# Attention's scores issued as four strips of 32 stationary columns

**Profiler page.** How to read it: one execution, slowest core, us unless ns; L and a number is a source line. 1 busy time by engine, 2 the same in 40 slices (tenths; PEclk the granted TensorE clock), 3 DMA queues, 4 the chain that set the end, 5 groups by cost and what they waited for, 6 DMA issues and landing times. The chain is left out here.

```text
span 3189.5 us, 57742 instructions
## 1 busy us (share of the span) xinstructions
PE 2930.0 (92%) x20896; PEld 2052.0 (64%) x20896; DVE 2261.5 (71%) x3172; ACT 1445.4 (45%) x2420; POOL 765.8 (24%) x833
## 2 busy tenths in 40 slices
PE   8969999999999998599699999999999995999998
PEld 4633333333333333255488888888888885999998
DVE  7977776777767774288678887788887883555554
ACT  4534766767667677000122233232332322565564
POOL 4530212121212122244222222222222220010111
PEclk9977999999999999565799999999999998999999
DMA  6783545454536360466534433344333344555663
GB/s 211 267 220 64 90 78 91 77 91 79 90 68 100 69 101 21 148 193 183 178 75 121 94 92 89 87 98 111 93 88 86 87 120 155 210 201 203 211 212 107
DMA packets 364918, 395.53 MB, mean 124 GB/s; under 512 B 19537, under 2 KB 316882, under 8 KB 354258
## 3 DMA queue, kind: packets, MB, share of 16 engines
q1 hardware_dynamic: 364754, 393.15, 48.5%
HBM read 224.01 MB, written 168.30 MB: 123 GB/s over the span
## 5 line engine op out<-in xcount | busy, mean ns | idle before, releaser
L637 DVE TENSOR_REDUCE att_mx<-att_row_ps 128x1 f32<-128x1024 f32 (+7 forms) x768 | 710.6, 955 | 280.3 <-PE att_row_ps L703 268.2
L599 ACT ACTIVATE att_probs<-att_col_ps 128x512 f32<-128x512 f32 (+3 forms) x1536 | 675.2, 492 | 352.1 <-PE att_col_ps L725 339.9
L1231 PE MATMUL disp_ring<-moe_phi,moe_xfT 128*128 (+1 forms) x4096 | 487.5, 278 | 31.8 <-ACT disp_kept L1194 27.0
L1231 PEld LDWEIGHTS disp_ring<-moe_phi,moe_xfT 128*128 128x128 f32 x4096 | 480.7, 194 | 51.2 <-ACT disp_kept L1194 35.0
L700 PE MATMUL att_row_ps<-att_k,att_q 96*128 96x512 bf16 (+3 forms) x1536 | 459.9, 343 | 54.1 <-DMA att_k<-parts 25.1
L725 PE MATMUL att_col_ps<-att_q,att_k 99*128 99x512 bf16 (+3 forms) x1536 | 455.9, 336 | 40.7 <-ACT att_probs L599 20.5
L1218 POOL TENSOR_TENSOR disp_probs<-disp_probs,disp_inverse 128x1024 f32<-128x1024 f32 x128 | 301.1, 2352 | 797.4 <-DVE disp_inverse L1147 797.4
L1245 PE MATMUL disp_slots_ps<-disp_xf,disp_probs 128*128 128x256 f32 x2048 | 466.6, 381 | 5.9 <-POOL disp_probs L1218 5.9
L1199 ACT ACTIVATE disp_probs<-disp_probs 128x1024 f32<-128x1024 f32 x128 | 135.3, 1057 | 741.9 <-DVE disp_probs L1131 741.9
L1245 PEld LDWEIGHTS disp_slots_ps<-disp_xf,disp_probs 128*128 128x128 f32 x2048 | 381.8, 191 | 54.1 <-POOL disp_probs L1218 6.9
L725 PEld LDWEIGHTS att_col_ps<-att_q,att_k 99*128 99x128 bf16 x1536 | 142.6, 98 | 359.3 <-issue 250.0
(11 more groups left out here) (114 smaller groups left out, 3856.1 us busy)
## 6 DMA issues: line engine op xcount, KB each, us to landing
logits<-disp_kept SPq DMA_DIRECT2D x128, 512.0 KB, 5.1
comb_rows<-logits SPq DMA_DIRECT2D x64, 1024.0 KB, 5.2
parts<-qkv_parts SPq DMA_DIRECT2D x64, 384.0 KB, 2.8
att_q<-parts SPq DMA_DIRECT2D x192, 128.0 KB, 5.0
att_k<-parts SPq DMA_DIRECT2D x192, 128.0 KB, 7.6
v_ones<-qkv_v_ones SPq DMA_DIRECT2D x16, 1024.0 KB, 5.5
att_v<-v_ones SPq DMA_DIRECT2D x32, 512.0 KB, 10.3
att_T<-att_o_sb SPq DMA_DIRECT2D x32, 512.0 KB, 3.2
```

What stands on the lines that cost most here:

```text
L599: ins = act.activation(probs[i][:, h, 0:width], col_ps[slot][:, 0:width], ACT.Exp, scale=float(HD) ** -0.5)
L637: ins = dve.tensor_reduce(dst, src, AX.X, ALU.max)
L1231: ins = pe.matmul(ring[slot][:, b, :], xfT[:, e, b * S + t * P:b * S + (t + 1) * P], phi_sb[:, e, bass.ds(c * P, P)], start=(e == 0), stop ...
```

**Timings so far.**

| what | value |
|---|---|
| profiled execution, its span | 3191.3 us, 3189.5 us |
| attention (value products, first and last start) | 284.1 to 1286.4 us |
| busy in 700 to 800 us: TensorE, its weight loads | 92.70 us (x690), 36.62 us (x687) |
| busy in 700 to 800 us: VectorE, ScalarE | 71.08 us, 68.86 us |
| granted TensorE clock there | 0.97 |
| row scores, L700 | x1536, 459.9 us busy |
| scores, L725 | x1536, 455.9 us busy |
| masks, L703 | x1024, 225.0 us busy |
| value products, L744 | x3072, 332.9 us busy |

**Computes.**

```python
qkv = Q @ W_packed + b_packed
q, k, v = jnp.split(qkv, 3, axis=-1)
qh, kh, vh = (heads(q), heads(k), heads(v))       # (8, 16, 1024, 16)
scores = jnp.einsum('bhqd,bhkd->bhqk', qh, kh) / scale
scores = jnp.where(causal, scores, -jnp.inf)
probs = jax.nn.softmax(scores, axis=-1)
attn = jnp.einsum('bhqk,bhkd->bhqd', probs, vh)
```

**Patch.** Each score, row score and mask matmul of 128 stationary columns becomes four matmuls of 32, each with its own weight load and its own 32 PSUM partitions; all four stream the same moving columns. The semaphore is raised by the last of the four. The value products are the same in other words, and the transpose of the shifts is left as it was.

```diff
+        def strip(j):
+
+            return slice(j * HPAD, (j + 1) * HPAD)
...
-                    dst = row_ps[slot][:, bank, 0:width]
                     diagonal = k0 + width == (qt + 1) * P
-                    ins = pe.matmul(dst, q_rows[g][0:SCORE_ROWS, h, qt * P:(qt + 1) * P], k_rows[g][0:SCORE_ROWS, h, k0:k0 + width],
-                                    start=True, stop=True)
+                    for j in range(QUAD):
+                        ins = pe.matmul(row_ps[slot][strip(j), bank, 0:width],
+                                        q_rows[g][0:SCORE_ROWS, h, qt * P + j * HPAD:qt * P + (j + 1) * HPAD],
+                                        k_rows[g][0:SCORE_ROWS, h, k0:k0 + width], start=True, stop=True, skip_group_check=True)
                     if diagonal:
-                        ins = pe.matmul(row_ps[slot][:, bank, width - P:width], identb[:, :], maskb[:, :],
-                                        start=False, stop=True, skip_group_check=True)
+                        for j in range(QUAD):
+                            ins = pe.matmul(row_ps[slot][strip(j), bank, width - P:width], identb[:, strip(j)], maskb[:, :],
+                                            start=False, stop=True, skip_group_check=True)
...
-                    pe.matmul(col_ps[slot][:, 0:width], k_rows[g][0:SCORE_ROWS + SHIFT_ROWS, h, kt * P:(kt + 1) * P],
-                              q_rows[g][0:SCORE_ROWS + SHIFT_ROWS, h, q0:q0 + width], start=True, stop=True
-                              ).then_inc(col_ready[slot], 1)
+                    for j in range(QUAD):
+                        ins = pe.matmul(col_ps[slot][strip(j), 0:width],
+                                        k_rows[g][0:SCORE_ROWS + SHIFT_ROWS, h, kt * P + j * HPAD:kt * P + (j + 1) * HPAD],
+                                        q_rows[g][0:SCORE_ROWS + SHIFT_ROWS, h, q0:q0 + width], start=True, stop=True,
+                                        skip_group_check=True)
+                    ins.then_inc(col_ready[slot], 1)
...
-                        ins = pe.matmul(o_ps[h * HPAD:(h + 1) * HPAD, first:HALF], v_ones[g][:, kt, h * HPAD:(h + 1) * HPAD],
+                        ins = pe.matmul(o_ps[strip(h), first:HALF], v_ones[g][:, kt, h * HPAD:(h + 1) * HPAD],
                                         probs[i][:, h, 0:width], start=(kt == 0), stop=last, skip_group_check=True)
```

**Estimate beforehand.** The prediction took TensorE to bound attention and summed 3191 - 74 (tiling changes removed) + 20 (masks) + 4 (returning waits) = 3141 us. It forecast 3140 us, range 3085 to 3250, with chance 0.55 for faster.

**Effect.** About level: a run takes 0.47% more time than it did.

The change made the kernel slower by half a per cent: 3207.54 us (median of 7 runs, 3200.52 to 3213.87) against 3192.08 us of the kernel before in the same runs, a ratio of 1.0047 (95% interval 1.0034 to 1.0060).

A forecast was written before the change was run, and what follows sets the result against it.

The forecast's parts named there:

- the price of the added instructions: Scores, rows and masks: 4096 pairs of load and matmul become 16384, hidden under 512-wide streams, charged only at masks, 20 us.
- 20 us at the masks: A mask has only 0.06 us to hide strip starts; 0.02 us more allowed for each of 1024 masks.
- TensorE bounds attention: In 700 to 800 us TensorE is busy 92.70 us, VectorE 71.08, ScalarE 68.86, so its losses between matmuls set the end.
- changing the tiling costs about 0.21 us around each of 384 sets of value products: Going to strips and back around each value-product set costs 0.21 us; removing it from 384 sets gains 81 us.
- 31 transposes take back 6: The transpose of the shifts stays untiled and pays the tiling change 31 times, 6 us, leaving about 74 us gain.
- 4 us of returning waits on ScalarE and VectorE: Both engines have room, but some of the gain in attention returns as waits on them: 4 us.
- The term that the sum put at nothing: Fetching the added pairs of weight load and matmul on TensorE: the forecast's sum has no entry for it.
- The rival that the prediction named: Sustained strip pairs take 0.06 us each, a mask 0.24: 184 us more, less 74, about 3300 us; slower overall had chance 0.33.

**Why the prediction was wrong.**

Main cause: the four strips in place of each matmul made the program of TensorE too dense for its instruction fetch while data loads fill the DMA engines. The step that failed is the price of the added instructions: the prediction turned 4096 pairs of weight load and matmul into 16384, charged only 20 us at the masks for starting them, and put fetching them at nothing. With the loads left out the strips took 3144.79 us, with them 3207.54; the kernel before took 3192 us either way. Issue waits in attention rose from 20.1 to 67.9 us, and without the loads were 24.1.

- **That TensorE bounds attention, and that changing the tiling costs about 0.21 us around each of 384 sets of value products (81 us), of which 31 transposes take back 6: right.** From a 512-wide score's start to the end of the products was 1.31 us before and is 1.09 us after, 0.22 us less. With the masks alone put back to full tiling, each cost 0.19 us between strips. The Trainium skill, "TensorEngine Tiling (Array Packing)", Key Properties, says that switching tiling mode drains the engine; the traces agree and give it this price.
- **That the strips cost 20 us at the masks and 4 us of returning waits on ScalarE and VectorE: both sizes wrong, and they nearly cancel.** Free of the loads the change ended attention (last value product) at 1237.0 us against 1286.8 us for before, 50 us earlier, and the whole took 3145 us, where the prediction said about 3140. That this agrees is in part luck. Read from start to start in these two traces, the value products gave 87 us (about 0.23 us a set) and the transposes took back 7; the masks took nothing, as four strips of a mask take 0.06 us like the whole; waits for VectorE and ScalarE took 25 us more (103 against 78 us); the turn of the loop took 4 us more (24.1 against 20.4). That is 87 - 7 - 25 - 4 = 51 us.
- **The term that the sum put at nothing: fetching 12288 more pairs of weight load and matmul.** The 96 more packets of 16 KB are 1.58 MB, little for DMA; but one packet can stand behind a burst of loads, and then the array runs dry, as at 552.3 us: 99.4% of the sixteen engines on data, the instruction packet from 553.52 to 554.78 us, the next strip at 556.00. All 22 stalls of over 0.7 us in the body of the loop end 1.2 to 1.6 us after such a packet. The cost between 300 us and attention's end, against the same strips without loads: 67.9 - 24.1 = 44 us of waits, and (68.3 - 41.0) / 2 = 14 us from work at 1.2 GHz after the stalls (41.0 us is that clock's time without the loads), an upper estimate as not all of that time was busy. That is 58 of the 60 us by which attention ended later (1297.3 against 1237.0 us). The gain of 50 us turned into a loss of 11 us at attention's end; the other 5 of the 16 us between the profiled executions arose behind it and were not traced to a cause.
- **The rival that the prediction named (strip pairs sustained at no less than 0.06 us, each mask at 0.24 us, 3300 us): wrong.** A mask of four strips took 0.06 us in the middle of a long run of strips. It looked for the limit in the issue of one instruction; it was in the delivery of blocks of 256.

The Trainium skill, "Runtime: NRT & Kernel Launch", Instruction fetch mechanics, says that the sequencer streams the program in blocks of 16 KiB through its own DMA queue and that crossing a block is mostly hidden. The size agrees with the trace (96 packets for 24576 instructions), and the hiding holds for the kernel before, which has no issue wait in the body of the loop; after the change it does not, and the measurement decides. The same section warns that a taken branch to a target outside the two blocks at hand forces a fetch; here the turn of the loop costs 3.1 to 3.5 us each time before and 4.0 to 4.5 us after, with two packets of instructions at each turn.

With as many instructions but no strips (each matmul cut into four along its moving columns), stalls inside groups appeared too, 44.8 us of issue waits in all, in a kernel of 3282.48 us whose own smaller pieces cost 60 to 70 us more: beside the loads, the program's length is enough, strips are not needed for it.

**What to carry to other kernels.**

When a change multiplies instructions on an engine that is already the bound, count the 16 KB blocks per microsecond and look at what else is in the DMA engines at that time: a late fetch shows as an "issue" wait inside a group of identical instructions, with data on the DMA engines just before and a packet of instructions that ends 1.2 to 1.6 us ahead of the restart (here). The longer stalls are then paid twice, as idle time and as matmuls at the lower clock behind them. Waits shorter than a matmul's record show no idle time between matmuls; read them from start to start, or from the weight loads. Where tilings alternate on TensorE, read the price from start to start around the odd one out (0.19 to 0.22 us here), and ask whether removing it needs more instructions than the loads leave room to fetch.

**What the runs showed of the hardware.**

- Four strips of 32 columns, each with its own weight load, run at the pace of one whole matmul down to 128 moving columns (0.06 us for the four).
- Four matmuls of 32 moving columns with 128 stationary ones took 0.10 us, about 0.026 us each, where one of 128 moving columns took 0.06.
- Leaving out nearly all loads of attention (the data queue's share in attention fell from 44.5% to 4.5% in the kernel before and from 42.8% to 4.8% in the change) moved the kernel before not at all (ratio 0.9995) and the change by 63 us: the loads delayed only the longer program.
- After the end of a late packet of instructions TensorE started again 1.2 to 1.6 us later, in 22 of 22 stalls.
